# The last phase of a graph network's kernel: a bitwise threshold search in place of rank counts, and rows prepared among the feed-forward's chunks

## The diff under test

The constants' five loads move into the phase before. The blocks are still prepared in five groups, but only the first before the chunks; groups 1 to 4 are prepared among the parts of chunks 0 to 3. The bias is added on DVE; elu takes two operations (exp with a bias of -1, then min and max, then two adds with the residual). ACT normalises the rows (`norm`) and makes rows plus normalised rows as one scaled copy (`twice`), so POOL adds nothing. Transposes go two blocks to a buffer. The rank counts, the weights' way to memory and `wb` are gone. In their place DVE finds the threshold, the 1561st largest weight, digit by digit among chunks 4 and 5: one round for the sign, then eight rounds of three or four bits, each of which compares all weights with up to 15 candidates, sums over partitions by a matmul with ones on PE, and reads the counts back; one more round settles ties by node order. The down-projection's result waits unscaled in `xn4` (`lower`) until the weights are known (`finish`). Chunk 0's four down-projections run ahead of chunk 1's parts. The output's stores are in two pieces of partitions each. Cut here: places and semaphores of tiles, most removed lines (they stand in the kernel above), unchanged lines.

```diff
+DIGITS = [(28, 7)] + [(sh, 15) for sh in range(24, -1, -4)]
...
     block = p5.enter_context(nc.Block())
+    @block.sync
+    def _(sp):
+        sp.dma_start(bgb[:, :], a["L1_gnn_b"].partition_broadcast(PB)).then_inc(s_b6, 16)
+        sp.dma_start(wrb[:, :], a["L1_ffn_wr"].partition_broadcast(PB)).then_inc(s_b6, 16)
+        sp.dma_start(brb[:, :], a["L1_ffn_br"].partition_broadcast(PB)).then_inc(s_b6, 16)
+        sp.dma_start(b2b[:, :], a["L1_ffn_b2"].partition_broadcast(PB)).then_inc(s_b6, 16)
+        sp.dma_start(bf1[:, :], a["L1_ffn_b1"]).then_inc(s_b6, 16)
...
+SEARCH = 4
+TURNS = [(5 * c + i, n) for c in range(NB // 5) for i, n in ((0, 2), (2, 2), (4, 1))]
+ROUNDS = 1 + len(DIGITS)
 with ExitStack() as p6:
-    psT6 = [p6.enter_context(nc.psum_tensor(f"psT6{i}", [128, 2, 128], F32)) for i in range(2)]
+    psT6 = [p6.enter_context(nc.psum_tensor(f"psT6{i}", [128, 2, 256], F32)) for i in range(2)]
     psU = [p6.enter_context(nc.psum_tensor(f"psU{i}", [128, CB * PB], F32)) for i in range(UP)]
     psD = [p6.enter_context(nc.psum_tensor(f"psD{i}", [PB, D], F32)) for i in range(2)]
+    psC = psT6[0][0:PB, 0, 0:1 + NB]
+    psB = psT6[0][0:PB, 1, 0:NB]
     block = p6.enter_context(nc.Block())
+    def turned(g):
+        b, n = TURNS[g]
+        return psT6[g % 2][:, :, 0:n * PB], slice(PB * b, PB * (b + n))
...
         ov = out[0].rearrange("(b p) d -> p b d", p=PB)
         for b0, n in CHUNKS:
             sp.wait_ge(s_fin, b0 + n)
-            sp.dma_start(ov[:, b0:b0 + n, :], outb[:, b0:b0 + n, :]).then_inc(s_out, 16)
-        sp.wait_ge(s_out, 16 * len(CHUNKS))
+            for lo, hi in SPLIT:
+                sp.dma_start(ov[lo:hi, b0:b0 + n, :], outb[lo:hi, b0:b0 + n, :]).then_inc(s_out, 16)
+        sp.wait_ge(s_out, 32 * len(CHUNKS))
     @block.gpsimd
     def _(pool):
-        ch = Chain(pool, s_be)
+        ch = Chain(pool, s_k6)
+        nc.gpsimd.memset(less1[:, :], -1.0).then_inc(s_k6, 1)
+        ch.n += 1
         ch.step(nc.gpsimd.memset(earlier[:, :], 1.0))
...
+        ch.step(nc.gpsimd.affine_select(out=earlier[:, :], in_=earlier[:, :], compare_op=ALU.is_gt, fill=0.0,
+                                        base=0, pattern=[[1, PB]], channel_multiplier=-1))
+        ch.step(nc.gpsimd.memset(ones6[:, :], 1.0))
+        for k, (sh, n) in enumerate(DIGITS):
+            ch.step(nc.gpsimd.tensor_scalar(tab[:, k, 0:n], iota[0:PB, 1:1 + n], float(1 << sh), None, ALU.mult))
...
     def _(act):
-        for c in range(5):
+        def lifted(c):
             act.wait_ge(s_og, c + 1)
...
+            if c >= 4:
+                act.wait_ge(s_fold, c - 3)
+            nc.scalar.activation(eg[:, c % 4, :, :], og[:, 5 * c:5 * c + 5, :], ACT.Exp, bias=less1[:, :]).then_inc(s_eg, 1)
+        def spread(c):
+            act.wait_ge(s_v6, c + 1)
+            nc.scalar.activation(sd6[:, 5 * c:5 * c + 5], mv6[:, 5 * c:5 * c + 5, 1], ACT.Sqrt).then_inc(s_d6, 1)
+        def norm(c):
+            act.wait_ge(s_sc6, c + 1)
+            for b in range(5 * c, 5 * c + 5):
+                nc.scalar.activation(xn4[:, b, :], x2[:, b, :], ACT.Identity, bias=nm6[:, b:b + 1],
+                                     scale=rs6[:, b:b + 1]).then_inc(s_n6, 1)
+        def twice(c):
+            for b in range(5 * c, 5 * c + 5):
+                nc.scalar.activation(x2[:, b, :], x2[:, b, :], ACT.Identity, bias=nm6[:, b:b + 1],
+                                     scale=rp6[:, b:b + 1]).then_inc(s_x6, 1)
+        def high_x(g):
+            act.wait_ge(s_t6, g + 1)
+            t, cols = turned(g)
+            nc.scalar.activation(xt6[:, 0, :, cols], t, ACT.Copy, scale=XS).then_inc(s_th, 1)
+        act.wait_ge(s_k6, 1)
+        for c in range(3):
+            lifted(c)
+        spread(0)
+        norm(0)
+        for g in range(3):
+            high_x(g)
         n = 0
-        act.wait_ge(s_b6, 80)
         for c, (b0, nb) in enumerate(CHUNKS):
             w = nb * PB
             for m in range(FM):
...
                     act.wait_ge(s_fd, CHUNKS[c - 2][0] + CHUNKS[c - 2][1])
                 nc.scalar.activation(fh[:, c % 2, 0, m, 0:w], gl[:, n % UP, 0:w], ACT.Copy, scale=HS).then_inc(s_gh, 1)
                 n += 1
+                if c < 4:
+                    if m == 1:
+                        spread(c + 1)
+                    if m == 2:
+                        norm(c + 1)
+                    if m == 4:
+                        high_x(3 * c + 3)
+                        high_x(3 * c + 4)
+                    if m == 6:
+                        high_x(3 * c + 5)
+                if c == 0 and m == 5:
+                    lifted(3)
+                    lifted(4)
+                if c < 5 and m == 7:
...
     @block.vector
     def _(dve):
         ch = Chain(dve, s_c6)
         dve.wait_ge(s_b6, 80)
         v = acc[:, :, :].rearrange("p b (h f) -> p (b h) f", h=NH)
+        ch.mark(nc.vector.tensor_scalar(bgb[:, :], bgb[:, :], 1.0, None, ALU.add))
         ch.step(nc.vector.tensor_scalar(den[:, :], v[:, :, OD], 1e-12, None, ALU.max))
         ch.step(nc.vector.reciprocal(den[:, :], den[:, :]))
-        for c in range(5):
+        def lift(c):
             hs = slice(5 * c * NH, 5 * (c + 1) * NH)
...
+            o_ = og[:, 5 * c:5 * c + 5, :].rearrange("p b (h f) -> p (b h) f", h=NH)
+            ch.step(nc.vector.tensor_tensor(o_, v[:, hs, 0:OD], den[:, hs].unsqueeze(2).to_broadcast([PB, 5 * NH, OD]),
+                                            ALU.mult))
+            nc.vector.tensor_tensor(o_, o_, bgb[:, :].unsqueeze(1).to_broadcast([PB, 5 * NH, OD]), ALU.add).then_inc(s_og, 1)
+        def fold(c):
             cs = slice(5 * c, 5 * c + 5)
-
+            e_ = eg[:, c % 4, :, :]
+            dve.wait_ge(s_og, c + 1)
             dve.wait_ge(s_eg, c + 1)
-            ch.step(nc.vector.tensor_scalar(eg[:, cs, :], eg[:, cs, :], 1.0, -1.0, ALU.min, ALU.add))
-            ch.step(nc.vector.tensor_tensor(eg[:, cs, :], og[:, cs, :], eg[:, cs, :], ALU.max))
-            ch.step(nc.vector.tensor_tensor(x2[:, cs, :], x2[:, cs, :], eg[:, cs, :], ALU.add))
-            normalise(dve, ch, x2, xn4, c, s_v6, s_d6, s_n6)
+            ch.step(nc.vector.scalar_tensor_tensor(e_, e_, 1.0, og[:, cs, :], ALU.min, ALU.max))
+            ch.step(nc.vector.scalar_tensor_tensor(x2[:, cs, :], e_, -1.0, x2[:, cs, :], ALU.add, ALU.add))
+            dve.sem_inc(s_fold, 1)
+            for b in range(5):
+                ch.mark(nc.vector.bn_stats(bst6[:, b, :], x2[:, 5 * c + b, :]))
+            dve.wait_ge(ch.sem, ch.n)
+            for b in range(5):
+                ch.mark(nc.vector.bn_aggr(mv6[:, 5 * c + b, :], bst6[:, b, :]))
+            dve.wait_ge(ch.sem, ch.n)
+            nc.vector.tensor_scalar(mv6[:, cs, 1], mv6[:, cs, 1], LN_EPS, None, ALU.add).then_inc(s_v6, 1)
+        def scales6(c):
+            cs = slice(5 * c, 5 * c + 5)
+            dve.wait_ge(s_d6, c + 1)
+            ch.step(nc.vector.reciprocal(rs6[:, cs], sd6[:, cs]))
+            ch.mark(nc.vector.tensor_scalar(rp6[:, cs], rs6[:, cs], 1.0, None, ALU.add))
+            ch.step(nc.vector.scalar_tensor_tensor(nm6[:, cs], mv6[:, cs, 0], -1.0, rs6[:, cs], ALU.mult, ALU.mult))
+            dve.sem_inc(s_sc6, 1)
+        def logits(c):
             for b in range(5 * c, 5 * c + 5):
+                dve.wait_ge(s_n6, b + 1)
                 ch.mark(nc.vector.scalar_tensor_tensor(junk_d[:, b % 5, :], xn4[:, b, :], 1.0, wrb[:, :], ALU.mult,
                                                        ALU.mult, accum_out=wv[:, b:b + 1]))
-            for b in range(max(5 * c - 5, 0), 5 * c):
-                halves_x(b)
             dve.wait_ge(ch.sem, ch.n)
...
+        def low_x(g):
+            dve.wait_ge(s_th, g + 1)
+            t, cols = turned(g)
+            nc.vector.scalar_tensor_tensor(xt6[:, 1, :, cols], t, XS, xt6[:, 0, :, cols],
+                                           ALU.mult, ALU.subtract).then_inc(s_tl, 1)
+        def sign_count():
+            ch.step(nc.vector.tensor_scalar(wv[:, :], wv[:, :], brb[:, :], None, ALU.add))
+            nc.vector.tensor_scalar(met[:, 0, :], wv[:, :], 0.0, 0.0, ALU.is_ge, ALU.add,
+                                    accum_out=cn[:, 0:1]).then_inc(s_cn, 1)
+        def sign_known():
+            dve.wait_ge(s_cs, 1)
+            ch.step(nc.vector.tensor_scalar(few[:, 0:1], psC[:, 0:1], float(KEPT), None, ALU.is_ge))
+            ch.mark(nc.vector.tensor_scalar(few[:, 1:2], few[:, 0:1], 2.0, -1.0, ALU.mult, ALU.add))
+            ch.step(nc.vector.tensor_scalar(few[:, 2:3], few[:, 0:1], float(2 * KEPT - N - 1), float(N - KEPT + 1),
+                                            ALU.mult, ALU.add))
+            ch.step(nc.vector.tensor_scalar(mag[:, :], wv[:, :], few[:, 1:2], None, ALU.mult))
+        def digit_count(k):
+            n = DIGITS[k][1]
+            if k:
+                ch.step(nc.vector.tensor_tensor(cand[:, 0:n], tab[:, k, 0:n], pre_i[:, :].to_broadcast([PB, n]),
```

(202 more changed lines are left out.)

93 lines of the change are left out of this document (4 added, 89 removed).

## The program it belongs to

```python
def _L1_gnn_ref(h, W, Wl, Wr, b, edge_index):      # 4 heads of 64
    ...
    w = e / jnp.maximum(rowsum, EPS)[src]
    heads = [jax.ops.segment_sum(w[:, hd:hd + 1] * x[dst], src, num_segments=N) for hd in range(H)]
    out = jnp.stack(heads, axis=1)
    out = jax.nn.elu(out + b)
    ...

def _L1_ffn_ref(x, attention_mask, wr, br, w1, b1, w2, b2):
    weights = (jnp.einsum('bsd,do->bso', x, wr) + br)[..., 0]
    k = max(1, int(CAPACITY * s))
    kk = k - 1 if k > 1 else 1
    _, idx = jax.lax.top_k(weights, k)
    sel_idx = idx[:, :kk]
    sel = jnp.take_along_axis(x, sel_idx[:, :, None], axis=1)
    h = jax.nn.gelu(jnp.einsum('bkd,dh->bkh', sel, w1) + b1)
    y = jnp.einsum('bkh,hd->bkd', h, w2) + b2
    w_sel = jnp.take_along_axis(weights, sel_idx, axis=1)
    y = y * w_sel[..., None]
    batch_idx = jnp.arange(b)[:, None]
    processed = jnp.zeros_like(x).at[batch_idx, sel_idx].set(y)
    return processed + x
...
    x = x + _L1_gnn_ref(_layernorm(x, axis=-1), ...)
    x = x + _L1_ffn_ref(_layernorm(x, axis=-1)[None], ...)[0]
    return x
```

## Baseline

| | |
|---|---|
| time, median of 3 runs (range) | 2442.72 us (2441.84 to 2443.51) |
| the profiled execution's own time, its span | 2447.71 us, 2446.0 us |
| busy in the span: PE, DVE, ACT, POOL | 1842.6, 1503.4, 627.9, 1372.5 us |
| mean granted TensorE clock | 0.778 of full speed |
| the last phase | from 2152.4 us to the end |
| its first 2153 to 2261 us: DVE busy, PE busy | 91.9 us, 12.3 us |
| loads of the constants, which DVE waits for | end at 2159.0 us, 4.7 us after the last is issued |
| a group's statistics on DVE | 1.74 (sums) + 0.44 + 0.17 us |
| one block's weight on DVE, with its read-out | 0.95 us |
| starts of successive pairs of low halves in a chunk | 2359.59, 2365.67 us |
| last matmul of a down-projection, end of the span | 2439.5, 2446.0 us |
| granted clock, 2284 to 2304 us | 0.50 of full speed |
| its rest, 2284 to 2446 us: DVE busy, PE busy | 148.8 us, 128.1 us |

### One profiled run, no edit

One profiled execution on the slowest core, in us unless ns is written; L12 is line 12 of the kernel. 1 busy time (PEld: TensorE's weight loads), 2 busy tenths in 40 slices (PEclk: granted clock), 3 DMA queues, 4 the chain that ended last, 5 costly groups with the idle time before them and its releaser, 6 DMA issues. The chain is left out here.

```text
span 2446.0 us, 37019 instructions
## 1 busy us (share of the span) xinstructions
PE 1842.6 (75%) x9564; PEld 1312.8 (54%) x9565; DVE 1503.4 (61%) x3325; ACT 627.9 (26%) x1252; POOL 1372.5 (56%) x1387
## 2 busy tenths in 40 slices
PE   2879999988997977109999995368888888811687
PEld 2667777763443447106666663256566566601366
DVE  7666644447557867713333333647777777678698
ACT  4000000004546654513333332121111111111342
POOL 3777777762777740464445445847777777632000
PEclk8565555558998987559999998569988989855798
DMA  7333333333002024321111111321111111300100
GB/s 226 105 101 103 105 104 104 105 97 116 1 1 54 1 75 158 97 75 35 37 35 39 37 37 44 89 64 28 28 28 28 28 28 28 27 5 0 26 26 28
DMA packets 113005, 144.03 MB, mean 59 GB/s; under 512 B 46718, under 2 KB 82430, under 8 KB 112822
## 3 DMA queue, kind: packets, MB, share of 16 engines
q0 software_dynamic: 60160, 86.81, 14.8%
q1 hardware_dynamic: 52787, 56.58, 7.7%
HBM read 114.00 MB, written 29.18 MB: 59 GB/s over the span
## 5 line engine op out<-in xcount | busy, mean ns | idle before, releaser
L497 PE MATMUL psA<-oh,G 128*128 128x128 f32 x1568 | 444.9, 448 | 64.0 <-DMA G<-xn_d,gat_i 34.3
L595 POOL DMA_INDIRECT rec_d<-rec,posd x392 | 393.4, 1004 | 167.2 <-issue 124.6
L1500 POOL DMA_INDIRECT g<-tab_d,recs x416 | 395.8, 951 | 148.6 <-issue 126.5
L312 POOL DMA_INDIRECT G<-xn_d,gat_i x392 | 379.5, 968 | 146.4 <-issue 138.8
L497 PEld LDWEIGHTS psA<-oh,G 128*128 128x128 f32 x1568 | 351.2, 312 | 157.5 <-issue 98.3
L1649 PE MATMUL psS<-vv,oh 128*125 128x260 f32 x832 | 290.1, 496 | 92.7 <-DVE acc L1581 92.5
L840 PE MATMUL psZ<-z,W 128*128 (+1 forms) x1344 | 264.1, 359 | 26.0 <-DVE z L739 26.0
L447 DVE TENSOR_TENSOR accT<-accT,psA 128x256 f32 x392 | 165.0, 421 | 170.4 <-PE psA L497 144.3
L1649 PEld LDWEIGHTS psS<-vv,oh 128*125 128x125 f32 x832 | 162.1, 226 | 190.7 <-DVE acc L1581 163.0
L642 ACT ACTIVATE z<-psZ,vec 128x500 f32 (+2 forms) x112 | 70.8, 634 | 643.1 <-PE psZ L833 533.3
L1246 PE MATMUL psH<-we,xh 128*128 x1344 | 215.1, 310 | 0.7 <-issue 0.6
(11 more groups left out here) (257 smaller groups left out, 2760.1 us busy)
## 6 DMA issues: line engine op xcount, KB each, us to landing
raw<-in_L_ffn_w SPq DMA_DIRECT2D x16, 682.0 KB, 10.2
xs_d<-zero SPq DMA_DIRECT2D x1, 7168.0 KB, 23.8
xs<-xs_d SPq DMA_DIRECT2D x56, 128.0 KB, 2.1
y_d<-yv POOLq DMA_DIRECT2D x56, 128.0 KB, 2.0
g<-tab_d,recs POOLq DMA_INDIRECT x416, 2.5
G<-xn_d,gat_i POOLq DMA_INDIRECT x392, 2.7
rec_d<-rec,posd POOLq DMA_INDIRECT x392
raw<-in_L_ffn_w SPq DMA_DIRECT2D x16, 384.0 KB, 10.1
```

The source lines that it names most:

```text
L312: pool.indirect_dma_start(out=G[:, i, :], out_offset=None, in_=xn_d, in_offset=bass.IndirectOffsetOnAxis(ap=gat_i[:, t:t + 1], axis=0)).th ...
L497: last = nc.tensor.matmul(psA[i // 2][:, i % 2, h, :], G[:, i, 128 * h:128 * (h + 1)], oh[:, i, :], start=True, stop=True)
L595: pool.indirect_dma_start(out=rec_d.rearrange("p (t r) -> (p t) r", r=2), out_offset=bass.IndirectOffsetOnAxis(ap=posd[:, t:t + 1], axis=0 ...
L1500: pool.indirect_dma_start(out=g3[:, n % BODY, j, :], out_offset=None, in_=tab_d, in_offset=bass.IndirectOffsetOnAxis(ap=recs[:, t, 1:2], a ...
```

## Expected

It took VectorE's chain of waits in the last phase, then rank counts stretching pairs to 6.1 us, as the bound. A new timeline, chunks starting near 2182, ended near 2372 instead of 2446, 74 us less: 2369 us, range 2346 to 2398.

## Timing with the edit

The kernel now needs 3.4% less time.

The changed kernel takes 2359.26 us (median of 4 runs, 2358.15 to 2360.08) against 2443.11 us of the kernel before on the same chip: 83.9 us less. The ratio is 0.9655, 95% interval 0.9638 to 0.9672.

The account below looks back on a forecast made before the run.

Parts of the forecast that it names:

- phase start to first gelu: Last phase before the chunks: denominators 1.1, three lifts of 3.0 + 1.5, fold and statistics 5.4, scales about 3, turning about 6.
- chunk 0: First feed-forward chunk, set by VectorE: fine halves 5.4, fold 5.4, two lifts 9, logits 4.9, rest 3, stalls 4; 32 us.
- chunk 1: Second feed-forward chunk: begins with four down-projections, nothing beside them, partly at half clock; 33 us.
- chunk 2: Third feed-forward chunk, with preparation inside: VectorE 20 and TensorE 24 us with some stalls; 28 us.
- chunk 3: Fourth feed-forward chunk, with preparation inside: VectorE 20 and TensorE 24 us with some stalls; 28 us.
- chunk 4: Fifth feed-forward chunk: threshold search on VectorE against 20.7 us of TensorE; 24 us.
- chunk 5: Sixth feed-forward chunk: threshold search on VectorE against 20.7 us of TensorE; 24 us.
- chunk 6 and tail: Last feed-forward chunk and the end of the kernel: 21 us, the span ending near 2372 instead of 2446.
- The two terms that are off by 10 us together: The stage before the chunks, which were to start near 2182 us, and chunk 0, forecast at 32 us.
- a lift at 3.0 + 1.5 us: VectorE's multiply and bias in the preparation: three before the first fold, two more in chunk 0 at 9 us together.
- some stalls: Waiting allowed in chunks with preparation inside: 4 us in chunk 0, no separate size within the 28 us of chunks 2 and 3.
- The way to the other side: Gaps from interleaved preparation keep TensorE's clock at 0.5: pair 10.3 us, chunk 41, about 2480 us; held unlikely, slower 0.02.

## Afterwards

### Why the prediction was right, and where its sum was off

The prediction was 2369 us with a range of 2346 to 2398; measured were 2359.3 us, 83.9 us less than before where 74 were forecast. The main cause of the gain is that the choice of the nodes no longer costs counts and transfers: the kernel before without either took 2395.5 us, 47.2 us less. Next comes GpSimd, whose additions had blocked VectorE: with its five additions of rows and normalised rows merely begun later, the kernel before took 2429.1 us, 13.6 us less. (Put back into the changed kernel, the same additions cost only 3.2 us, 2362.4 us, with overlapping intervals.) The loads of the constants in the phase before gave 8.0 us by themselves (2434.7 us), 6.4 us of it in the stage before the first up-projection, where 4.7 us were forecast. The three together, with the five additions on VectorE, took the kernel before to 2381.3 us, 59.8 us less. The interleaving, which is most of the new code, gave 7.3 us: the changed kernel with all preparation ahead of the chunks took 2366.6 us. The search in place of the counts takes 5 us back (2354.4 us without it). What remains, some 13 us by the totals and 17 by the stages, goes to the preparation's new form: bias additions off GpSimd, elu in two operations, normalising on ScalarE, transposes in pairs. These were not separated. With everything prepared ahead of the chunks, the new form takes 72.5 us to the first up-projection, where the old one took 90.7 us with the constants loaded early and GpSimd's five additions of rows and normalised rows gone. A large part may be the bias additions: beside them VectorE's five multiplications took 15.15 us in the kernel before and 7.10 us without company, and the first group's two next operations 3.50 and 4.05 us, which later groups do in 0.82 and 1.49. No run moved the bias additions alone.

The prediction gave a new timeline of the phase. Its terms, beside what the trace of the changed kernel shows (boundaries: first gelu at 2170.8 us, then TensorE's down-projections):

| step | predicted | measured |
|---|---|---|
| phase start to first gelu | 29.5 | 23.9 |
| chunk 0 | 32 | 27.6 |
| chunk 1 | 33 | 34.4 |
| chunk 2 | 28 | 29.4 |
| chunk 3 | 28 | 25.1 |
| chunk 4 | 24 | 24.8 |
| chunk 5 | 24 | 23.3 |
| chunk 6 and tail | 21 | 21.7 |

- *The two terms that are off by 10 us together have mostly one cause.* The prediction priced a lift at 3.0 + 1.5 us and a group's weights at 4.9 us, from rows in which GpSimd was adding at the same time, and booked the additions' leaving GpSimd as work added to VectorE. Alone, the multiplication takes 1.4 us, and five weight operations take 2.1 us. The mean of 0.95 us for one weight operation was four of 0.41 us and one of 3.09 us that had waited out an addition of 3.12 us. The three lifts before the first fold were thus 4.5 us too dear, of the 5.6 us by which the start is off; the two lifts and the weights in chunk 0 were 5.8 us too dear, where the term is off by 4.4. The 13.6 us that VectorE regained when the additions left GpSimd were no term of the prediction.
- *That the interleaved preparation would stall the chunks was right, but not why.* The prediction let VectorE's work set chunk 0 and allowed "some stalls", a size that it took from no row; that chunks 1 to 3 came out at 88.9 us where it had 89 is in part luck. No engine's total work sets them: with the same operations in another order the chunks took 165.3 us instead of 183.2 us, at 110 us of VectorE and 110 us of ScalarE in both, and the kernel 2336.5 us. TensorE was idle 13 us less there and, at a slightly higher granted clock, busy 5 us less. One part was not in the prediction at all: ScalarE now changes its table twice for every group's root, among gelus. With the root replaced by a copy, nine loads of 1.28 us went and the kernel took 2353.6 us, 5.7 us less.
- *Chunks 4 and 5 came out as summed*, 48.1 us against 48, with a search round of 2.0 us of VectorE, as estimated, and a pair of parts of 6.7 us while two rounds stand in it. The sum allowed 3.3 us a chunk beyond TensorE's 20.7 us; without the search the chunks fell by 6.2 us in all. The cost is the wait: TensorE stands 1.0 us before every second round's sum until VectorE has counted.
- *The way to the other side did not come.* The prediction feared that TensorE's granted clock would stay at 0.5 through the chunks. It was 0.52 up to the first up-projection, 0.77 in chunk 0, 0.85 in chunk 1 and 1.00 from 2257 to 2349 us. Its price, about 2480 us, was somewhat high by its own terms: a start at 2182 us, six chunks of 41 us and a last one of twice 21 us end near 2470.
- *The size of the interleaving was never asked.* The prediction listed the preparation of 20 of 25 blocks as removed from the path and preparation inside chunks 0 to 3 as added, without the difference. 51 us left the front of the phase and 43 us came back in the chunks, as the kernel with all preparation ahead of them shows.

### What to carry to other kernels

Moving work under a busy engine pays only what the order of each engine's program lets it pay: put each link of a chain (fold, root, norm, transpose) one or more steps of the host loop behind the one it waits for, and put the longest chains where the host engine has a long stretch without need of the others. Before pricing an operation from its mean, look at its smallest and largest time; one member of a group that lasts about as long as a neighbour's instruction that runs beside it (here 3.09 us beside 3.12) points to a lock; take the neighbour away and see whether it goes. A count over all elements can often be a short search with small matmuls, but each round is a round trip between engines, and its answer should be asked for no earlier than it can be ready (asking a step later was not tried here).

### What the runs showed of the hardware that was not expected

- A VectorE operation with both inputs in SBUF waited until a GpSimd addition that was under way had ended: 3.09 us beside 3.12 us, instead of 0.41 us. Both sides wait: a GpSimd addition that takes 2.89 us by itself took 3.79 us where a VectorE addition had begun first.
- One input does not exempt an operation: min and add on 125x1280 f32, with one tensor input, took 3.50 us beside a GpSimd addition and 0.82 us in the four groups without one.
- Each load of ScalarE's table is 1.28 us, and twelve of them stood in one phase of 210 us; with the root replaced by a copy, three. Where the load came before the data, ScalarE sat 3.7 us more at the root's wait with gelu's input ready behind it.
- The phases ahead, the same but for five small loads, ended up to 7.7 us apart in different executions (2144.7 to 2152.4 us at the start of the last phase), so effects of a few us are better read from the stage than from the total.
